# A graph network in five passes: messages turned by transposes, the last pass's inputs made ready in the max pass, other gathered tiles

## What was changed

Four things. (1) In the max pass a message tile is turned by a transpose and no longer by a product with the identity; the product that adds the weighted edge term comes last in the group and no longer first. (2) The counts of one type for l3 are made in chunks 3 to 187, and what l3 begins with moves into the max pass: its first slab is loaded in chunks 150 and 156 and its first type made in chunks 176 and 180, its first two batches of one-hots are made in chunks 194 and 198, and source tiles 22 to 43 are loaded from chunk 192 on; the others are loaded behind the pass. (3) l3 begins with seven stretches of matrix products, each of which waits only for its own seven source tiles, and TensorE and VectorE no longer wait at the end of the max pass for its stores. (4) The gathered tiles of l0, l1a, l1b and l3 become 17, 17, 25 and 22 (15, 15, 24 and 24 before), and the other tiles are matrix tiles.

```diff
--- before
+++ after
@@ -99,11 +99,13 @@
 
 
 
-FEW = (1, 5, 8, 12, 15, 18, 21, 25, 28, 31, 34, 38, 41, 44, 46)
-MANY = tuple(sorted(FEW + (3, 9, 11, 17, 23, 27, 32, 42, 47)))
-GATHERED = {"l0": FEW, "l1a": FEW, "l1b": MANY, "l3": MANY}
+FEW = (1, 4, 7, 10, 13, 16, 18, 21, 24, 27, 30, 33, 36, 38, 41, 44, 46)
+MORE = tuple(sorted(FEW + (3, 12, 23, 32, 47)))
+MANY = tuple(sorted(MORE + (9, 26, 40)))
+GATHERED = {"l0": FEW, "l1a": FEW, "l1b": MANY, "l3": MORE}
 COUNTED = tuple(j for j in range(NT) if j not in FEW)
-TYPED = tuple(j for j in range(NT) if j not in MANY)
+LEFT = tuple(j for j in range(NT) if j not in MANY)
+TYPED = tuple(j for j in range(NT) if j not in MORE)
 SPAN = 18
 SPAN_EDGES = SPAN * P - REC_STEP + 1
 SPANS = -(-len(MANY) * SPAN // P)
...
@@ -123,20 +125,28 @@
 PARKED = 3 + 2 + 1 + 2
 
 
-TYPED_FROM = 3
+TYPED_FROM, TYPED_UNTIL = 3, 188
+FIRST_SLAB_AT = (150, 156)
+FIRST_TYPE_AT = (176, 180)
+FIRST_HOT_AT = (194, 198)
+SOURCES_AT = {192: ((22, 28),), 194: ((28, 35),), 196: ((35, 40),), 203: ((40, 42), (42, 44))}
+SOURCES_LAST = ((0, 7), (7, 14), (14, 21), (21, 22)), ((44, 47), (47, 48), (48, 49))
 
 
 PREPARED = ("compared", "tile_index", "bounds", "step_tile", "bad", "flag", "slots", "mask", "bases")
 PREPARED_BY_TENSOR = ("counted", "spread", "bad_summed", "slots_turned")
 SLOTS = {"l0": 14, "l1a": 14, "l1b": 14, "l3": 14}
 BATCH = 6
-LEAD, REST = {"l0": 4, "l1a": 2, "l1b": 2, "l3": 4}, 2
+JUNKS = 3
+LEAD, REST = {"l0": 4, "l1a": 2, "l1b": 2, "l3": 7}, 2
 TRAIL = {"l0": 14, "l1a": 14, "l1b": 7, "l3": 0}
-FIRST_STEPS = {"l3": SPAN + BATCH}
 
 
 BEGUN = {"l0": "l1a", "l1a": "l1b"}
...
@@ -258,8 +268,7 @@
     lead = LEAD[layer]
     each = (len(stretches) - lead - TRAIL[layer]) / (len(GATHERED[layer]) * (SPAN + REST))
     steps = [(lead + each * (n * (SPAN + REST) + t + 1), ("rows", j, t)) for n, j in enumerate(GATHERED[layer]) for t in range(SPAN)]
-    order = [step for _, step in steps[:FIRST_STEPS.get(layer, 0)]]
-    del steps[:len(order)]
+    order = []
     for n, stretch in enumerate(stretches):
         while steps and steps[0][0] <= n:
             order.append(steps.pop(0)[1])
...
@@ -412,7 +421,7 @@
 
 
     e.wait_ge(*p.at(p.stages[p.layer][-1], NG - 1))
-    if p.dense and p.layer in BEGUN and e in (k.nc.tensor, k.nc.vector):
+    if p.regular and p.layer in (*BEGUN, "l2") and e in (k.nc.tensor, k.nc.vector):
         return
     for what in (REGULAR_OUTPUTS if p.regular else OUTPUTS)[p.layer]:
         e.wait_ge(*p.stored(what, NG - 1))
...
@@ -1079,10 +1088,14 @@
     return (banks_of(g)[0], banks_of(g)[2]) if len(banks_of(g)) == 4 else banks_of(g)
 
 
-def typed_unit(c):
-    n = c - TYPED_FROM
-    return divmod(n, UNITS) if 0 <= n < UNITS * len(TYPED) else None
+def typed_at(unit):
+    return TYPED_FROM + unit * (TYPED_UNTIL - TYPED_FROM) // (UNITS * len(TYPED))
+def typed_units(c):
+    return [divmod(unit, UNITS) for unit in range(UNITS * len(TYPED)) if typed_at(unit) == c]
 
 
 def typed_slab_stored(k, i):
...
@@ -1179,16 +1190,16 @@
             T.wait_ge(k.sem("l2_message"), tiles[-1] + 1)
         if c:
             T.wait_ge(k.sem("l2_scanned"), c)
-        if p.regular:
-            T.wait_ge(k.sem(f"load_mask_{c % 2}"), 32 * (c // 2 + 1))
-            T.matmul(k.bank[TURN][:, 0:len(tiles) * P], k.WW9, k.W9[c % 2][:, 0:len(tiles) * P], start=True, stop=False)
         for q, i in enumerate(tiles):
             rows, turned = k.RG3[:, i % p.ring, UP:UP + H], k.bank[TURN][:, q * P:(q + 1) * P]
             if p.regular:
                 T.wait_ge(*p.landed(i))
-                t = T.matmul(turned, rows, k.IDENT, start=False, stop=i == tiles[-1])
+                T.matmul(turned, rows, k.IDENT, is_transpose=True, start=q == 0, stop=False)
             else:
                 t = T.transpose(turned, rows, k.IDENT)
+        if p.regular:
+            T.wait_ge(k.sem(f"load_mask_{c % 2}"), 32 * (c // 2 + 1))
+            t = T.matmul(k.bank[TURN][:, 0:len(tiles) * P], k.WW9, k.W9[c % 2][:, 0:len(tiles) * P], start=False, stop=True)
         t.then_inc(k.sem("l2_turned"), 1)
 
     turn_messages(0)
...
@@ -1199,14 +1210,16 @@
         if c + 1 < NCH:
             turn_messages(c + 1)
         steps(k.slots[c][2])
-        if p.regular and typed_unit(c):
-            tensor_typed_counts(k, *typed_unit(c))
+        for i, u in typed_units(c)[:1] if p.regular else ():
+            tensor_typed_counts(k, i, u)
         T.wait_ge(k.sem("l2_scanned"), c + 1)
         if c:
             T.wait_ge(k.sem("l2_back_copied"), c)
         for q in range(len(chunk_tiles(c))):
             t = T.transpose(k.bank[BACK][:, q * P:(q + 1) * P], k.SCAN[c % 2][:, q * P:(q + 1) * P], k.IDENT)
         t.then_inc(k.sem("l2_back"), 1)
+        for i, u in typed_units(c)[1:] if p.regular else ():
+            tensor_typed_counts(k, i, u)
         steps(k.slots[c][3])
     steps(k.slots[NCH][0])
     if p.regular:
...
@@ -1296,8 +1309,13 @@
         message((c + 2) * CH + 2)
         steps(k.slots[c][2])
         message((c + 2) * CH + 3)
-        if p.regular and c + 2 >= TYPED_FROM and (c + 2 - TYPED_FROM) % 2 == 0:
-            vector_typed_one_hots(k, (c + 2 - TYPED_FROM) // 2)
+        for i, u in typed_units(c + 2) if p.regular else ():
+            if u % 2 == 0:
+                vector_typed_one_hots(k, 4 * i + u // 2)
+        if p.regular and c in FIRST_TYPE_AT:
+            vector_first_type(k, Plan(k, "l3", True), 0, FIRST_TYPE_AT.index(c))
+        if p.regular and c in FIRST_HOT_AT:
+            vector_rows_hot(k, Plan(k, "l3", True), FIRST_HOT_AT.index(c))
         steps(k.slots[c][3])
     steps(k.slots[NCH][0])
     for s in range(STEPS - ADD_LAG, STEPS):
...
@@ -1412,6 +1430,12 @@
         S.wait_ge(k.sem("typed_units"), UNITS * (i + 1))
         S.dma_start(k.typed_dram[i], k.TSLAB[i % 2].rearrange("p s d -> p (s d)")).then_inc(typed_slab_stored(k, i)[0], 16)
 
+    def first_slab(h):
+        messages_stored(k, p, 23)
+        S.wait_ge(*typed_slab_stored(k, 0))
+        load_typed_slab(k, Plan(k, "l3", True), 0, h)
     load_mask(0)
     load_mask(1)
     if p.regular:
...
@@ -1419,13 +1443,20 @@
         load_keys(1)
         S.dma_start(k.SRCG[:], k.span3_dram).then_inc(k.sem("load_nodes"), 16)
     for c in range(NCH):
-        if p.regular and typed_unit(c - 2) and typed_unit(c - 2)[1] == UNITS - 1:
-            store_typed(typed_unit(c - 2)[0])
-            load_keys(typed_unit(c - 2)[0] + 2)
+        for i, u in typed_units(c - 2) if p.regular else ():
+            if u == UNITS - 1:
+                store_typed(i)
+                load_keys(i + 2)
         if c + 2 < NCH:
             load_mask(c + 2)
         for which in k.slots[c]:
             steps(which)
+        if p.regular and c in FIRST_SLAB_AT:
+            first_slab(FIRST_SLAB_AT.index(c))
+        for a, b in SOURCES_AT.get(c, ()) if p.regular else ():
+            for i in (len(TYPED) - 2, len(TYPED) - 1):
+                S.wait_ge(*typed_slab_stored(k, i))
+            load_messages(k, p, a, b)
     steps(k.slots[NCH][0])
     if not p.regular:
         for i in range(N_ET - AHEAD, N_ET):
...
@@ -1433,20 +1464,15 @@
         S.dma_start(k.SRC[:], k.src3_dram).then_inc(k.sem("load_src3"), 16)
     else:
         S.wait_ge(p.product, STEPS)
-        early = [g for stage, g in p.due.values() if stage == "lo"]
-        for g in early:
-            load_messages(k, p, g)
+        for a, b in SOURCES_LAST[0]:
+            load_messages(k, p, a, b)
+        messages_stored(k, p, 43)
+        load_typed_slab(k, Plan(k, "l3", True), 1, 0)
+        for a, b in SOURCES_LAST[1]:
+            load_messages(k, p, a, b)
+        load_typed_slab(k, Plan(k, "l3", True), 1, 1)
     for stage, g in p.tail:
         node(stage, g)
-    if p.regular:
-        for i in (len(TYPED) - 2, len(TYPED) - 1):
-            S.wait_ge(*typed_slab_stored(k, i))
-        for i, h in ((0, 0), (0, 1), (1, 0)):
-            load_typed_slab(k, Plan(k, "l3", True), i, h)
-        for g in range(NG):
-            if g not in early:
-                load_messages(k, p, g)
-        load_typed_slab(k, Plan(k, "l3", True), 1, 1)
 
 
 
...
@@ -2679,13 +2705,40 @@
 
 
 
-def load_messages(k, p, g):
-    S = k.nc.sync
-    S.wait_ge(*p.stored("l3", g))
-    S.wait_ge(*p.stored("l3b", g))
-    S.dma_start(k.YP[:, gslice(g), :], k.pieces["l3"].rearrange("(t p k) c -> p t (k c)", p=P, k=2)[:, gslice(g), :]).then_inc(
-        k.sem("park"), 16)
+def messages_stored(k, p, j):
+    for g in range(max(group_of(j) - 1, 0), group_of(j) + 1):
+        for what in ("l3", "l3b"):
+            k.nc.sync.wait_ge(*p.stored(what, g))
+def load_messages(k, p, a, b):
+    messages_stored(k, p, b - 1)
+    k.nc.sync.dma_start(k.YP[:, a:b, :], k.pieces["l3"].rearrange("(t p k) c -> p t (k c)", p=P, k=2)[:, a:b, :]).then_inc(
+        k.sem(f"load_messages_{a // POS}"), 16)
+def messages_loaded(k, q):
+    loads = sum(SOURCES_AT.values(), ()) + SOURCES_LAST[0] + SOURCES_LAST[1]
```

(43 more changed lines are left out.)

## The program it belongs to

```python
def L0(h): z = relu(((1 + eps) * h + segment_sum(h[src], dst)) @ W1.T + b1)
           return relu(layernorm(z @ W2.T + b2 + h) * gamma + beta)
def conv(h, Wl, bl, Wr, scale):                       # L1: twice, 128 -> 256 -> 128
    agg = segment_sum(l2norm(h)[src], dst)            # self loops added
    return l2norm((l2norm(agg) * norm(h) * scale) @ Wl + bl + h @ Wr)
def L2(z): msgs = z[dst] @ Wd + z[src] @ Ws + edge_weight[:, None] * ww + bm
           agg = segment_max(msgs, dst)               # the max pass
           return relu(z @ W1a + agg @ W1b + b1) @ W2 + b2
def L3(X): m = where(type == 0, X[src] @ W_data.T + b_data, X[src] @ W_control.T + b_control)
           return relu(segment_sum(m, dst) + X @ W_self.T + b_self)
for layer in (L0, L1, L2, L3): x = layernorm(x + layer(x))
```

## The kernel as it stood

| | before |
|---|---|
| three runs | 3466.21, 3468.63, 3492.23 us |
| profiled execution | 3482.08 us, span 3478.3 us |
| TensorE busy | 2983.7 us (86%) |
| GpSimd busy | 2311.0 us (66%) |
| VectorE, ScalarE busy | 1693.2 us (49%), 953.4 us (27%) |
| mean granted TensorE clock | 0.92 |
| max pass: first and last turning of a message tile | starts 1718.7 and 2828.0 us |

### Profiler output for the unedited kernel

One profiled execution on the slowest core, in us unless ns is written; L12 is line 12 of the kernel. 1 busy time (PEld: TensorE's weight loads), 2 busy tenths in 40 slices (PEclk: granted clock), 3 DMA queues, 4 the chain that ended last, 5 costly groups with the idle time before them and its releaser, 6 DMA issues.

```text
span 3478.3 us, 59682 instructions
## 1 busy us (share of the span) xinstructions
PE 2983.7 (86%) x22100; PEld 2138.2 (61%) x22100; DVE 1693.2 (49%) x3978; ACT 953.4 (27%) x2526; POOL 2311.0 (66%) x2287
## 2 busy tenths in 40 slices
PE   3888888799999999999588887888888858888888
PEld 2454444466668889898466665666666644545554
DVE  7566666333332222222267766776777652333323
ACT  2556656233332111111123322333333320000000
POOL 4765653476753777776377777777777736777776
PEclk7899999999999999999789889898989778999999
DMA  6554544676765777776544434344444456666664
GB/s 174 181 178 154 180 169 145 227 236 202 237 208 199 235 245 239 242 240 209 140 116 124 124 95 136 114 134 123 126 124 126 118 183 246 222 216 205 206 205 151
DMA packets 281639, 620.38 MB, mean 178 GB/s; under 512 B 58811, under 2 KB 192964, under 8 KB 273798
## 3 DMA queue, kind: packets, MB, share of 16 engines
q1 hardware_dynamic: 177222, 376.81, 31.5%
q0 software_dynamic: 102400, 238.30, 24.2%
q10 hardware_dynamic: 1728, 1.38, 0.1%
HBM read 472.17 MB, written 144.12 MB: 177 GB/s over the span
## 4 chain that ended last, share of the span: by engine, by line
PE 63%; DVE 10%; DMA 7%; POOL 7%; issue 6%; ACT 6%; DVEq 1%; SPq 0%; ACTq 0%; POOLq 0%
PE banks L1716 29%; PE banks L1189 6%; PE banks L440 5%; PE banks L528 5%; DMA ring_of_rows<-message_pieces,span_sources 5%; POOL ring_of_rows L1783 5%; PE banks L1737 4%; PE banks L1735 3%; PE banks L1208 3%; POOL arena L490 2%; PE banks L503 2%; PE banks L1184 2%; ACT arena L1355 1%; PE banks L1832 1%; DVE arena L467 1%
## 5 line engine op out<-in xcount | busy, mean ns | idle before, releaser
L1716 PE MATMUL banks<-arena 128*128 128x384 bf16 (+1 forms) x9457 | 1503.5, 310 | 23.8 <-DVE arena L1951 23.8
L1716 PEld LDWEIGHTS banks<-arena 128*128 128x128 bf16 x9457 | 920.1, 99 | 445.6 <-issue 33.0
L490 POOL DMA_INDIRECT arena<-tab_l,ring_of_rows x831 | 828.7, 997 | 338.3 <-issue 305.0
L1783 POOL DMA_INDIRECT ring_of_rows<-message_pieces,span_sources x432 | 458.4, 1061 | 199.2 <-issue 105.4
L1783 POOL DMA_INDIRECT arena<-h_pieces,span_sources x432 | 414.8, 960 | 206.6 <-issue 93.2
L440 PE MATMUL banks<-arena 128*128 x1758 | 384.8, 322 | 166.7 <-DVE arena L467 78.5
L1761 DVE TENSOR_TENSOR arena<-iota_bf,span_targets 128x768 bf16<-128x768 bf16 x234 | 129.8, 557 | 668.1 <-PE banks L1735 414.9
L440 PEld LDWEIGHTS banks<-arena 128*128 128x128 f32 x1758 | 294.3, 218 | 228.1 <-issue 225.6
L1783 POOL DMA_INDIRECT ring_of_rows<-x_pieces,span_sources x270 | 296.2, 1097 | 186.0 <-PE banks L1735 118.5
L467 DVE TENSOR_TENSOR arena<-arena,banks 128x129 f32 x879 | 250.4, 285 | 299.5 <-PE banks L440 228.2
L1783 POOL DMA_INDIRECT ring_of_rows<-l_pieces,span_sources x270 | 264.2, 979 | 183.5 <-DMA l_pieces<-arena 70.7
(11 more groups left out here) (246 smaller groups left out, 2988.6 us busy)
## 6 DMA issues: line engine op xcount, KB each, us to landing
arena<-edge_counts SPq DMA_DIRECT2D x84, 896.0 KB, 5.2
arena<-edge_counts SPq DMA_DIRECT2D x84, 672.0 KB, 4.7
edge_counts<-arena SPq DMA_DIRECT2D x34, 1568.0 KB
typed_counts<-arena SPq DMA_DIRECT2D x25, 1568.0 KB
arena<-scan_mask SPq DMA_DIRECT2D x208, 128.0 KB
arena<-typed_counts SPq DMA_DIRECT2D x25, 896.0 KB, 7.5
arena<-typed_counts SPq DMA_DIRECT2D x25, 672.0 KB, 6.2
arena<-tab_l,ring_of_rows POOLq DMA_INDIRECT x831
```

The lines of the kernel that those rows point to most:

```text
L490: k.nc.gpsimd.indirect_dma_start(k.RG3[:, i % p.ring, at:at + width], None, table, bass.IndirectOffsetOnAxis(ap=k.SRC[:, i:i + 1], axis=0) ...
L1716: t = T.matmul(k.bank[i % N_SUMS][:, 0:rows.shape[-1]], counts[:, s, :], rows, start=s == 0 and n == 0, stop=s == NT - 1 and n == len(term ...
L1783: G.indirect_dma_start(k.rows[p.layer][s % n], None, k.pieces[p.layer], bass.IndirectOffsetOnAxis(ap=k.SRCG[:, at:at + 1], axis=0)).then_i ...
```

## On the chip

The kernel now needs 0.95% more time.

The changed kernel takes 3513.69 us (median of 20 runs) against 3479.17 us for the kernel before (20 runs): a ratio of 1.0095, 95% interval 1.0075 to 1.0116. It is 1% slower; 3365 us was forecast. Spans are compared with spans and medians with medians.

The account below looks back on a forecast made before the run. It took GpSimd's gathers to limit the max and last passes, TensorE the three earlier ones; 25 + 45 + 35 = 105 us off 3468.6 gave about 3365 us, 8 times in 10 between 3320 and 3425.

Parts of the forecast that it names:

- The second term: Last pass: matrix products start at about 2855 us and gathers fall from 432 to 396; 45 us less.
- the first: Max pass: turning by transposes frees TensorE, gathers set the floor; 25 us less after 16 more units of typed counts.
- the third: Three earlier passes, TensorE nearly full: matrix tiles replaced by gathered ones save 2 x 5 + 2 x 8 + 10, about 35 us.
- the floor of a chunk: Max pass: GpSimd's four gathers at 0.997 us plus 0.30 us gap give 5.2 us a chunk, 1080 us in all.
- Turning by transposes: Max pass: a tile costs TensorE 0.191 us instead of 0.343 us by products; 126 us of busy time go.
- The strongest way to the other side: Max pass: TensorE's clock stays low, chunks stretch to 6 us, 156 us more, about 3520 us; slower by over 1%: 0.03.

## Afterwards

### Why the prediction was wrong

The forecast was 3365 us, 105 us less than the 3468.6 us known then: 25 us from the max pass, 45 from the last pass and 35 from the three passes ahead. The changed kernel took 3513.69 us against 3479.17, 1% more. The second term came out; the first had the wrong sign, and the third was three times too large.

**The main cause: the count units were put closer together than one to a chunk.** The max pass makes the counts of one edge type for the last pass in its gaps, eight units of work a tile, and before, every chunk of four edge tiles held at most one unit. The change fits 216 units into 185 chunks, so that 31 chunks hold two. There is one pair of PSUM banks for the counts and ScalarE has to empty it between two units, so TensorE waits 1.5 us for the copy in each of these chunks; VectorE waits for count products that still read its one-hot buffer (60.0 us in 35 waits, before none), also in chunks with one unit, since its turn now often comes before the older unit is counted; the next turning comes late, and GpSimd, whose gathers may run only a little ahead of it, idles 161.8 us for TensorE, before 33.2. The pass grew from 1107.4 to 1214.2 us. With the units of the kernel before put as close together and nothing else changed the time rose by 2.7% (ratio 1.0266, 1.0212 to 1.0320), about 93 us, and the pass of its profiled execution by 68.0 us. With one unit a chunk and 24 of the 216 units left out, the changed kernel took 3457.31 us, ratio 0.9925 (0.9884 to 0.9967), its pass 74.6 us less, of which the units left out are at most some 12 us.

So the spacing is some 60 to 70 of the 107 us in the profiled executions. The rest is not shown in its parts: with one unit a chunk the pass of the changed kernel was still 32.2 us longer than before. Its chunks took 5.54 us each, those of the kernel before with nothing but the transposes and the edge term last 5.55, and those of the kernel before 5.35, which points to the transposes at the lower clock. In the changed kernel, where the spacing already holds the pass up, going back to products shortened the pass by 12.7 us only. The parts do not add up as a plain sum: the 93 us, less the 58 us that the other passes gained, come to 35 us, near the 34.5 us measured, but that sum mixes medians with spans and leaves nothing for this rest, so how well it fits is partly luck.

**The step that failed** is the 25 us of gain in the max pass "after the 16 more units of typed counts". It took these units as additional busy time, and overlooked that their spacing changed from 1 chunk to 0.86. The 5.2 us that four gathers take as the floor of a chunk was nearly right: behind the last unit the changed kernel's chunks took 4.96 us each, but those with units took 5.98. A floor of one engine says nothing of the waits between TensorE, ScalarE and VectorE within one chunk; in the profiled executions the pass became 107 us longer and not 25 shorter.

**Turning by transposes brought nothing.** A transpose was to take 0.191 us of TensorE for the 0.343 us of a product, 126 us of busy time in all, and the profile shows 284.9 us become 183.2. Put alone into the kernel before, with the edge term moved to the end of its group, the transposes made it 0.3% slower (1.0029, 1.0004 to 1.0054); undone in the changed kernel they made no difference that can be told (1.0116, 1.0089 to 1.0143, against 1.0095, 1.0075 to 1.0116). TensorE was busy 884 of the 1060 us between 1730 and 2790 before and 886 after; what the transposes freed was given back: the granted clock of the pass fell from 0.87 to 0.67, and in the kernel with the transposes alone to 0.70, so that the other products, at the lower level of 1.2 GHz for more of the time, took longer: the one-hot sums 486.5 us for 384.8.

**The strongest way to the other side**, to a slower kernel, was named as the fall of the clock, with chunks of 6 us and 3520 us in all. The clock fell to 0.67, the chunks took 5.98 us and the time came out near 3520, but mostly by coincidence: with products in place of the transposes the clock was 0.83 again and the kernel took 3520.21 us. With one unit a chunk it was 0.70 and the kernel took 3457.31 us. Of the time lost, between 10 us (0.3%, by the medians of the kernel with the transposes alone) and 37 us (by the pass of its longest execution) goes with the transposes and their lower clock.

**The last pass** was forecast at 45 us less. From the last scan to the end it went from 650.0 to 602.1 us, 47.9 less, and 598 to 601 us in the variants of the changed kernel. Matrix products began 25 us behind the last scan and not 67, and 36 gathers fell away; the gathers were forecast at 1.36 us each and came every 1.40 us in both kernels (604.9 us for 432, 554.0 for 396). This step held, in its path and in its size. No run parts the earlier start from the fewer gathers.

**The three passes ahead** were forecast at 35 us less and gave 10.2 in the profiled execution (5 to 13 in those of the changed kernel's variants). The first pass gained: the second pass's first gather was at 621.2 us and not 643.4. Then 12 us of the 22 were lost again, since GpSimd's pace binds there too, which the sum by TensorE's products left out. The second pass gave back 5.5 us: its lead was 16.7 us at the third pass's first gather (1074.5 and not 1091.2). In the wide third pass 10 us were to be won by one more gathered tile. But its 432 gathers had already followed one another every 1.28 us, with TensorE busy 549 of 551 us: both engines were full. The 450 gathers ran from 1074.5 to 1641.5 us, 1.26 us each, which is just their 0.96 us and the gap of 0.30 us, and the last came 0.6 us later than before. TensorE's products waited 12.9 us for gathered rows there, against 0.8 us before, and 13.2 to 13.5 us in the variants. In the second pass that wait went from 8.5 to 18.2 us.

What stays open: how the loss from the spacing divides between VectorE's wait for the buffer and TensorE's wait for ScalarE, since no run gave either a further buffer alone, and what the 32 us are made of that are left in the pass with one unit a chunk.

### What to carry to other kernels

Work put into the gaps of a paced loop can cost by its spacing more than by its busy time: before placing it closer, count its buffers and ask, for each engine of the hand-over, which older unit it has to wait for at that very point of its own order. When a change takes work off one engine, price the gain by what sets the pace afterwards, here gathers at 1.26 us each in the third pass. A granted clock that falls need not be what costs the time; a run that brings the clock back with everything else the same tells whether the time depends on it.

### What was not expected of the hardware

TensorE's clock followed how much was given to it in a chunk, and not of what kind. With each message tile of the changed kernel transposed once it was 0.67 in the pass; with each tile transposed twice 0.82; with two further products a chunk 0.83; with products in place of the transposes 0.83. The Trainium skill ("TensorE: Matmul & The Clock Gate", Part 4: PE-mode transpose) says that transposes do not bring the full clock as other work does, since they do not count as busy in the same way. These transposes of 128x128 f32 did raise it, from 0.67 to 0.82, and here the measurement decides.

The added work was also free: the second transposes and the two products left the pass at 1195.4 and 1191.5 us, no longer than the 1214.2 us without them. At the higher clock TensorE was busy 866 and 859 of the 1060 us, with the added work in it, against 886 without.
